# A damped state-space recurrence rewritten in two instructions a step, with its scale moved into the norm rows and another order of work inside a group

## The chip, the core and the metric

The kernel runs on one core of a Trainium2 chip. The metric is device time in microseconds (us): 1580.79 us is the median of three runs before the change (1580.53, 1580.79 and 1588.64). One further execution was taken with the hardware profiler; all rows below are from that one.

## The reference, cut to what matters

The model is one block of three parts: a cross-attention of 1024 tokens on 16 contexts of 1601 keys, a state-space layer, and a small routed feed-forward layer. The change is in the state-space layer. Per head (32 heads, 32 states, width 32) and time step it computes

```python
bc = einsum(value, W_bc);  bc = bc / (sqrt(sum(bc * bc)) + EPS)     # Bz, Bx, Cz, Cx
S = 1.0 / (1.0 + dt * k + dt * dt * A)
z = S * (z - dt * A * s + dt * Bz * u)
s = s + dt * z + dt * Bx * u
y = Cz . z + Cx . s
```

followed by `y = (y + skip * value) * silu(gate)` and a product with `W_out`. Both the kernel before and the kernel after replace the scan over 32x32 states by a 2x2 linear recurrence for each (head, state), whose solutions over time ("planes") turn B and C into two long vectors. The y of a head is then a masked 64x64 matrix (time by time) applied to the values.

## The kernel before, in words

The state-space layer runs in two halves of 8 batches (`hf` 0 and 1); a half has 512 columns (64 time steps by 8 batches) and 8 groups `g` of 4 heads. `G = 8 * hf + g`.

A half does this. TensorE makes the values (L612), VectorE the convolution (L1329), ScalarE the SiLU. In half 0 only, VectorE first computes the step sizes dt and dk from two rows (`params`, L1269 to L1286), TensorE transposes them (L664), and `spread` broadcasts them by matmuls with selection matrices (L637) and ScalarE copies (L992) into `coef`. A coefficient set `u` holds 32 time steps of 4 groups; sets 0 and 1 are needed before group 0, the sets 2, 3, 4, 5 (half 0) and 6, 7 (half 1) are made inside the odd groups 1, 3, 5, 7 and 1, 3. `recur` (L1295 to L1308) steps through the time steps: three VectorE products or sums of 128 or 64 elements a step (L1302, L1304, L1307). Sets 0 and 1 (64 steps) run in one go ahead of group 0; later sets run as chunks of 16 steps, one after each group's vectors: 8 chunks in half 0 and 4 in half 1.

Then the 8 groups. For one group the parts are:

- `bc(g, j)`, j = 0..3: 24 matmuls with 512 columns (L689) into PSUM bank j.
- ScalarE takes each bank twice: the square into the tile `rn` (L1043) and the value into `raw` (L1049); before that it copies the transposed values, `ut` (L1038).
- `ss(g)`: 4 matmuls (8 records) that sum the squares over the 32 states (L699). `norm` on ScalarE: Ln, Exp, Ln, Exp (L1030 to L1034), which makes `rc`.
- SyncE stores `rc` to DRAM (L371), waits, and loads it spread over partitions into the same tile `rn` (L374, four transfers).
- `vectors(g)` on VectorE: `raw *= rn` (L1404) waits for those transfers; seven products and sums of 1024 elements follow (L1407 to L1416), with which `bt` and `ct` are ready.
- `kernels(g)` on TensorE (L728): 128 small matmul records; they wait for `bt` and `ct`. `masked(g)` on VectorE (L1358) takes them out of PSUM; `outputs(g)` on TensorE (L749) applies them to the values; VectorE adds the skip term (L1367).

The order is written out by hand and each engine runs its own list in order. A square of group g waits for L1404 of group g - 1 (semaphore `bc_normed`), because both use `rn`. `raw[j]` waits until the rows of the group before are used (`b_ready`, `c_rows_used`). `values(g)` are the transposes of L709. The functions the diff touches:

## Time and profile before

| | |
|---|---|
| median of 3 runs | 1580.79 us |
| profiled execution: time, span | 1594.4 us, 1592.7 us |
| PE busy | 1352.7 us, 85% of the span |
| DVE (VectorE) busy | 1058.1 us, 66% |
| ACT (ScalarE) busy | 597.6 us, 38% |
| mean granted TensorE clock | 0.901 of full |
| values and parameters, half 0 | 670 to 777 us of the span |
| start-up of the groups, half 0 | 777 to 834 us |
| groups and gate, half 0 | 834 to 1116 us |
| groups and gate, half 1 | 1178 to 1482 us |

The span runs from the first to the last instruction of that execution; its time is 1.7 us longer, and it is 13.6 us above the median of the three runs. Busy shares are averages over stages with different limits, so the prediction reads single stages. In a timeline row the columns are: start (us), duration (us), engine, line, operation, output<-inputs, shapes, count, and in brackets how long the engine sat idle before it and what ended that.

### The profile page before, as it was taken

How to read it: one execution, taken by the hardware profiler on the slowest of the kernel's cores; microseconds unless marked ns; L12 is line 12 of the kernel's file. 1: busy time of each engine (PE TensorE's matmuls, PEld its weight loads, DVE VectorE, ACT ScalarE, POOL GpSimd, SP SyncE). 2: the span in 40 equal slices, each digit the busy share in tenths (PEclk: the TensorE clock that was granted, in tenths of full speed). 3: DMA queues.
4: the chain of work that ended last, by engine and by line, in shares of the span. 5: the costliest groups of instructions: out<-in, count | busy, mean ns of one | idle time of the engine just before them, and what ended most of it. 6: DMA issues, size and time to landing. Idle time of an engine off the chain costs nothing.

```text
span 1592.7 us, 28420 instructions
## 1 busy us (share of the span) xinstructions
PE 1352.7 (85%) x11346; PEld 611.3 (38%) x11346; DVE 1058.1 (66%) x2150; ACT 597.6 (38%) x855; POOL 226.4 (14%) x169
## 2 busy tenths in 40 slices
PE   4489999999999999955859898986788989997778
PEld 2123333333333333322324454443333544453333
DVE  5897667766666676466887787767554777553642
ACT  2524444444554444525423323331343332222320
POOL 5266445554520000000000000000000000000000
PEclk9769899999999999977989998997799998997879
DMA  6178655665552210000222232321113334332101
GB/s 223 62 277 295 236 190 208 214 214 188 188 183 101 104 48 1 1 27 1 80 86 87 87 114 87 117 89 54 53 63 103 114 94 113 113 114 60 57 33 47
DMA packets 52028, 180.09 MB, mean 113 GB/s; under 512 B 6432, under 2 KB 6816, under 8 KB 49888
## 3 DMA queue, kind: packets, MB, share of 16 engines
q1 hardware_dynamic: 51936, 178.80, 33.0%
q8 instruction: 65, 1.06, 0.3%
q14 instruction: 27, 0.22, 0.0%
HBM read 147.32 MB, written 31.46 MB: 112 GB/s over the span
## 4 chain that ended last, share of the span: by engine, by line
PE 62%; DVE 21%; ACT 7%; DMA 4%; issue 4%; SPq 1%; POOL 1%; DVEq 0%; ACTq 0%; POOLq 0%
PE ps L550 13%; PE ps L689 12%; PE ps L507 7%; PE ps L483 6%; PE ps L535 6%; DMA arena<-norm_rows 3%; PE ps L728 3%; PE ps L612 3%; PE ps L818 3%; DVE arena L1307 2%; DVE arena L1302 2%; PE ps L882 1%; PE ps L595 1%; DVE wst L1329 1%; DVE arena L1208 1%
## 5 line engine op out<-in xcount | busy, mean ns | idle before, releaser
L949 ACT ACTIVATE arena<-ps 128x1024 f32<-128x1024 f32 (+1 forms) x208 | 211.4, 1024 | 261.7 <-PE ps L535 260.9
L1203 DVE TENSOR_REDUCE arena<-ps 128x1 f32<-128x400 f32 (+1 forms) x512 | 259.4, 567 | 44.7 <-PE ps L507 44.0
L689 PE MATMUL ps<-arena,wh 128*128 128x512 f16 x1024 | 253.3, 404 | 10.5 <-ACT arena L1020 10.5
L689 PEld LDWEIGHTS ps<-arena,wh 128*128 128x128 f16 x1024 | 103.0, 103 | 159.2 <-issue 47.9
L550 PE MATMUL ps<-arena 128*32 128x256 f32 (+1 forms) x1664 | 139.0, 406 | 26.0 <-ACT arena L949 24.7
L507 PE MATMUL ps<-arena 96*128 96x400 f16 (+1 forms) x512 | 150.4, 363 | 0.2
L535 PE MATMUL ps<-arena 104*128 (+2 forms) x416 | 126.7, 393 | 8.7 <-DVE arena L1208 8.7
L550 PE MATMUL ps<-arena,ones 128*32 128x256 f32 (+1 forms) x1664 | 132.2, 389 | 0.0
L689 PE MATMUL ps<-arena,wl 128*128 128x512 f16 x512 | 121.0, 379 | 0.0
L426 POOL TENSOR_TENSOR wl<-wst,wh 128x1024 f16<-128x1024 f32 x52 | 111.6, 2146 | 4.3
L1404 DVE TENSOR_TENSOR wst<-wst,arena 128x2048 f32<-128x2048 f32 x16 | 36.7, 2292 | 112.5 <-DMA arena<-norm_rows 112.5
L483 PE MATMUL ps<-arena 128*64 128x400 f32 (+1 forms) x512 | 96.8, 522 | 13.1 <-issue 13.1
L1302 DVE TENSOR_TENSOR arena<-arena 128x128 f32<-128x128 f32 x256 | 74.7, 292 | 32.8 <-ACT arena L992 24.3
L1043 ACT ACTIVATE arena<-ps 128x512 f32<-128x512 f32 x64 | 38.3, 598 | 153.3 <-PE ps L689 106.4
L1185 DVE SCALAR_TENSOR_TENSOR arena<-ps,arena 32x401 f16<-32x401 f32 (+1 forms) x64 | 36.5, 571 | 85.0 <-ACT arena L941 84.7
L728 PE MATMUL ps<-arena 32*64 32x64 f32 x2048 | 72.6, 307 | 18.7 <-issue 17.5
L422 POOL TENSOR_SCALAR wh<-wst 128x1024 f16<-128x1024 f32 x52 | 54.7, 1053 | 228.0 <-DMA wst<-in_w 197.2
L507 PEld LDWEIGHTS ps<-arena 96*128 (+1 forms) x512 | 39.6, 99 | 113.8 <-DVE arena L1203 92.7
L1307 DVE TENSOR_TENSOR arena<-arena 128x128 f32<-128x128 f32 x256 | 74.7, 292 | 8.7
L728 PEld LDWEIGHTS ps<-arena 32*64 32x64 f32 x2048 | 66.9, 217 | 28.4 <-issue 24.3
L447 PE MATMUL ps<-ident,arena 128*128 128x128 f32 x112 | 26.0, 389 | 60.7 <-DVE arena L1129 60.6
L689 PEld LDWEIGHTS ps<-arena,wl 128*128 128x128 f16 x512 | 50.1, 98 | 60.4
(209 smaller groups left out, 1787.6 us busy)
## 6 DMA issues: line engine op xcount, KB each, us to landing
arena<-in_ctx SPq DMA_DIRECT2D x16, 3202.0 KB, 11.2
wst<-in_w SPq DMA_DIRECT2D x52, 512.0 KB, 7.0
wh<-w SPq DMA_DIRECT2D x46, 512.0 KB, 3.7
wl<-w SPq DMA_DIRECT2D x46, 512.0 KB, 4.5
arena<-norm_rows SPq DMA_DIRECT2D x64, 256.0 KB, 4.8
w<-wh SPq DMA_DIRECT2D x48, 256.0 KB, 3.6
w<-wl SPq DMA_DIRECT2D x48, 256.0 KB, 5.1
norm_rows<-arena SPq DMA_DIRECT2D x16, 256.0 KB, 2.0
```

What stands on the lines that cost most here:

```text
L422: nc.gpsimd.tensor_scalar(wh[:, d, lo], st, WS, 0.0, ALU.mult, ALU.add).then_inc(s_whi, 1)
L426: nc.gpsimd.tensor_tensor(wl[:, d, lo], st, wh[:, d, lo], ALU.subtract).then_inc(s_wlo, 1)
L483: last = mm(o[64 * r:64 * r + 64, 0:n], wkv[:, c, :], ctx[u][:, c, k0:k0 + n], start=(c == 0), stop=(c == DC - 1))
L507: mm(o[:, 0:n], qs[0:96, bass.ds(b * 1024 + i * P, P)], ks[u][0:96, k0:k0 + n], start=True, stop=True).then_inc(s_item, 1)
L535: last = mm(ps[0:nk, 2 * s + q, :], ks[u][0:104, kt * P:kt * P + nk], qs[0:104, bass.ds(b * 1024 + q * 512, 512)], start=True, stop=True)
L550: last = mm(ps[32 * j:32 * j + 32, 4, 256 * k:256 * k + 256].rearrange("p (c t) -> p c t", c=DC), a, pr[s][0:nk, :].rearrange("p (c j t) - ...
L689: last = mm(bank(j), a[:, c, j % 2, :], b[:, c, :], start=(k == 0), stop=(k == 3 * VC - 1))
L728: last = mm(ps[T * e:T * e + T, 6 + h % 2, col:col + T], one_batch(bt[32 * h:32 * h + 32, j, :], 2 * bp + e), one_batch(ct[32 * h:32 * h + ...
L949: f(pr[s][0:nk, :].rearrange("p (q n) -> p q n", q=2), ps[0:nk, 2 * s:2 * s + 2, :], ACT.Exp, scale=SC).then_inc(s_exp, 1)
L1203: V.tensor_reduce(mxp[:, i, k:k + 1], ps[:, 5 + p % 3, 0:w], AX.X, ALU.max).then_inc(s_itemfree, 1)
L1302: V.tensor_tensor(rm.rearrange("p j (r s) -> p j r s", r=2), p_.unsqueeze(1).to_broadcast([P, 2, 2, NS]), coef[:, 0:2, k, :].unsqueeze(2). ...
L1307: V.tensor_tensor(w[:, :, t + 1, :], rm, sk[:, :, t, :], ALU.add).then_inc(s_rec, 1)
```

## The change: what it does

The recurrence is scaled by the running product of `1 + dk`, so that its matrix has ones on the diagonal. A step becomes: multiply both planes by their coefficient (128 elements), then add the result with its planes exchanged (128 elements). The third coefficient set goes: `coef` has two planes, a `spread` has 4 parts in place of 6. The product itself is computed once in `params` by 6 doubling steps, its inverse by Ln and Exp on ScalarE, and both go into the tile `growth`. The scale is brought back by one product of `rc` with `growth` on VectorE (`scaled`), and the store to DRAM now waits for that. To have each group's rows line up with `growth`, the sums of group g are written to rows 4g to 4g + 3 of each 32 (`head_of` is shifted).

The order inside a group changes too: `spread` moves up, `kernels(g - 1)` moves ahead of `bc(g, 3)`, the copy of `ut` moves behind the first square, and `masked(g)` moves ahead of the determinant and the skip term. In group 0 of half 0, set 1 is now spread after `ss(0)` and after `norm(0)`.

```diff
-        psi_all = [carve(2 * plane + 4 * NS) for _ in range(2)]
+        psi_all = [carve(2 * plane) for _ in range(2)]
...
-        coef = carve(3 * TH * NS).rearrange("p (j t s) -> p j t s", j=3, t=TH)
+        coef = carve(2 * TH * NS).rearrange("p (j t s) -> p j t s", j=2, t=TH)
+        growth = carve(2 * HT).rearrange("p (f t) -> p f t", f=2)
...
-                    sp.wait_ge(s_rc, G + 1)
+                    sp.wait_ge(s_rcs, G + 1)
                     sp.dma_start(rows16, rc).then_inc(s_rout, 16)
...
@@ PE, a group
-                    bc(g, 1)
                     if u is not None:
                         pe.wait_ge(s_utc, NG * hf + g + 1)
                         spread(u, 0)
                         spread(u, 1)
+                    bc(g, 1)
+                    if u is not None:
+                        for m in range(2, 4):
+                            spread(u, m)
                     bc(g, 2)
                     if u is not None:
-                        for m in range(2, 6):
-                            spread(u, m)
-                    bc(g, 3)
-                    if hf == 0 and g == 0:
-                        pe.wait_ge(s_utc, 1)
-                        for m in range(6):
-                            spread(1, m)
-                    if u is not None:
-                        pe.wait_ge(s_bcc, 6 * u + 6)
+                        pe.wait_ge(s_bcc, 4 * u + 4)
                     if g:
                         pe.wait_ge(s_utc, NG * hf + g + 1)
                         kernels(g - 1)
+                    bc(g, 3)
                     ss(g)
+                    if hf == 0 and g == 0:
+                        pe.wait_ge(s_utc, 1)
+                        for m in range(4):
+                            spread(1, m)
...
@@ ACT, ahead of the first spread
+                        act.wait_ge(s_prod, 1)
+                        link(f(prod_inv, prod[:, HB:HB + HT], ACT.Ln))
+                        f(prod_inv, prod_inv, ACT.Exp, scale=-1.0).then_inc(s_inv, 1)
+                        act.wait_ge(s_inv, 1)
+                        for e in range(2):
+                            own = slice(32 * e, 32 * e + 32)
+                            f(growth[0:32, e, :], prod[own, 0:HT], ACT.Copy)
+                            last = f(growth[64:96, e, :], prod_inv[own, :], ACT.Copy)
+                        last.then_inc(s_grow, 1)
...
@@ DVE, params
+                V.memset(prod[:, 0:HB], 1.0)
+                V.memset(growth, 1.0)
+                link(V.tensor_scalar(prod[:, HB:HB + HT], dk, 1.0, None, ALU.add))
+                for k in range(6):
...
+                last.then_inc(s_prod, 1)
+                dve.wait_ge(s_prod, 1)
+                grown, shrunk = y, dk
+                V.tensor_tensor(grown, dt, prod[:, 0:HT], ALU.mult)
+                dve.wait_ge(s_inv, 1)
+                link(V.tensor_tensor(shrunk, dt, prod_inv, ALU.mult))
...
@@ DVE, a step of the recurrence
-                    V.tensor_tensor(rm.rearrange("p j (r s) -> p j r s", r=2), p_.unsqueeze(1).to_broadcast([P, 2, 2, NS]),
-                                    coef[:, 0:2, k, :].unsqueeze(2).to_broadcast([P, 2, 2, NS]), ALU.mult).then_inc(s_rec, 1)
-                    V.tensor_tensor(w[:, 1, t + 1, :].rearrange("p (r s) -> p r s", r=2), q,
-                                    coef[:, 2, k, :].unsqueeze(1).to_broadcast([P, 2, NS]), ALU.mult).then_inc(s_rec, 1)
-                    dve.wait_ge(s_rec, r + 2)
-                    V.tensor_tensor(w[:, :, t + 1, :], rm, sk[:, :, t, :], ALU.add).then_inc(s_rec, 1)
-                    dve.wait_ge(s_rec, r + 3)
+                    V.tensor_tensor(rm.rearrange("p j (r s) -> p j r s", r=2), w[:, :, t, :].rearrange("p j (r s) -> p j r s", r=2),
+                                    coef[:, :, k, :].unsqueeze(2).to_broadcast([P, 2, 2, NS]), ALU.mult).then_inc(s_rec, 1)
+                    dve.wait_ge(s_rec, r + 1)
+                    V.tensor_tensor(w[:, :, t + 1, :], w[:, :, t, :], rm[:, ::-1, :], ALU.add).then_inc(s_rec, 1)
                     dve.wait_ge(s_rec, r + 2)
...
+                def scaled(g):
+
+                    G = NG * hf + g
+                    dve.wait_ge(s_rc, G + 1)
+                    dve.wait_ge(s_grow, 1)
+                    V.tensor_tensor(rc, rc, growth[:, hf, :], ALU.mult).then_inc(s_rcs, 1)
...
@@ DVE, the loop over groups
                 determinant(0)
+                scaled(0)
                 for g in range(NG):
                     vectors(g)
                     chunk(g)
+                    masked(g)
                     if g + 1 < NG:
+                        scaled(g + 1)
                         determinant(g + 1)
                     if g > 0:
                         outputs(g - 1)
-                    masked(g)
```

**TensorE, group 1 of half 0** (an odd group, so it has a `spread`). Its last rows before: `bc(1, 3)` (L689), `kernels(0)` (L728) and `ss(1)` (L699):

```order
L689 MATMUL ps<-arena,wh 128x512 [waits bc_copied]
L689 MATMUL ps<-arena,wh 128x512 x15
L689 MATMUL ps<-arena,wl 128x512 x8
L728 MATMUL ps<-arena 64x64 [waits b_ready,c_ready,ut_copied,coef_ready]
L728 MATMUL ps<-arena 64x64 x31
L728 MATMUL ps<-arena 64x64 [waits kernels_of_two_heads]
L728 MATMUL ps<-arena 64x64 x31
L699 MATMUL ps<-arena,head_of 32x512 [waits norm_log,bc_squared]
```

The same place after the change (L691 is `bc`, L730 `kernels`, L701 `ss`):

```order
L730 MATMUL ps<-arena 64x64 [waits b_ready,c_ready,ut_copied,coef_ready]
L730 MATMUL ps<-arena 64x64 x31
L730 MATMUL ps<-arena 64x64 [waits kernels_of_two_heads]
L730 MATMUL ps<-arena 64x64 x31
L691 MATMUL ps<-arena,wh 128x512 [waits bc_copied]
L691 MATMUL ps<-arena,wh 128x512 x15
L691 MATMUL ps<-arena,wl 128x512 x8
L701 MATMUL ps<-arena,head_of 32x512 [waits norm_log,bc_squared]
```

The 24 matmuls of `bc(g, 3)` stood in front of the instruction that waits for `b_ready` and `c_ready`; they now stand between it and the sum of squares.

**ScalarE, from the end of group 0 to the first `spread` of group 1, half 0.** Before (L1061 to L1063 is the inverse of the determinant, L1038 the copy of `ut`, L1043 a square, L1049 a copy to `raw`, L992 a copy of `spread`):

```order
L1063 ACTIVATE arena<-arena 128x512 [waits act_step]
L1038 ACTIVATE arena<-ps 128x512 [waits value_transposed]
L1043 ACTIVATE arena<-ps 128x512 [waits bc_normed,bc_products]
L1049 ACTIVATE wst<-ps 128x512 [waits b_ready]
L1043 ACTIVATE arena<-ps 128x512 [waits bc_normed,bc_products]
L1049 ACTIVATE wst<-ps 128x512 [waits b_ready]
L992 ACTIVATE arena<-ps 128x2x32x8 [waits coef_broadcast,recurrence_step]
```

After, from the last step of `norm(0)` on (L1045 is that step, L994 a copy of `spread`, L1051 a square, L1055 the copy of `ut`, L1061 a copy to `raw`):

```order
L1045 ACTIVATE arena<-arena 128x512 [waits act_step]
L994 ACTIVATE arena<-ps 128x2x32x8 [waits coef_broadcast,recurrence_step]
L994 ACTIVATE arena<-ps 128x2x32x8 [waits coef_broadcast] x3
L1073 ACTIVATE arena<-arena 128x512 [waits determinant]
L1074 ACTIVATE arena<-arena 128x512 [waits act_step]
L1075 ACTIVATE arena<-arena 128x512 [waits act_step]
L1051 ACTIVATE arena<-ps 128x512 [waits bc_normed,bc_products]
L1055 ACTIVATE arena<-ps 128x512 [waits value_transposed]
L1061 ACTIVATE wst<-ps 128x512 [waits b_ready]
L994 ACTIVATE arena<-ps 128x2x32x8 [waits coef_broadcast,recurrence_step]
```

The copy of `ut` now stands behind the square that waits for `bc_normed` of the group before, and set 1 is copied behind `norm(0)`.

**VectorE, between the last step of a chunk and the next L1404** (group 1 of half 0). Before:

```order
L1307 TENSOR_TENSOR arena<-arena 128x2x64 [waits recurrence_step]
L1391 TENSOR_TENSOR arena<-arena 128x512 [waits inverse_determinant,recurrence_step]
L1392 TENSOR_TENSOR arena<-arena 128x512
L1393 TENSOR_TENSOR arena<-arena 128x512 [waits dve_step]
L1367 SCALAR_TENSOR_TENSOR arena<-arena,skip,ps 128x512 [waits y_products]
L1358 TENSOR_TENSOR arena<-ps,causal 128x1024 [waits y_products,kernel_products]
```

After (L1389 is `masked`, L1382 `scaled`, L1422 to L1424 the determinant, L1398 the skip term):

```order
L1331 TENSOR_TENSOR arena<-arena 128x2x64 [waits recurrence_step]
L1389 TENSOR_TENSOR arena<-ps,causal 128x1024 [waits y_products,kernel_products,recurrence_step]
L1382 TENSOR_TENSOR arena<-arena 128x512 [waits growth_rows,norm_rows]
L1422 TENSOR_TENSOR arena<-arena 128x512 [waits inverse_determinant]
L1423 TENSOR_TENSOR arena<-arena 128x512
L1424 TENSOR_TENSOR arena<-arena 128x512 [waits dve_step]
L1398 SCALAR_TENSOR_TENSOR arena<-arena,skip,ps 128x512 [waits y_products]
```

`masked` moved ahead of the determinant, and `scaled`, for which the store of the norm rows waits, came in behind it.

## Rows read from the trace of the kernel before

**Rows 1.** The page, part 4: shares of the chain that ended last
```profile
PE 62%; DVE 21%; ACT 7%; DMA 4%; issue 4%; SPq 1%; POOL 1%; DVEq 0%; ACTq 0%; POOLq 0%
```

**Rows 2.** Busy time by stretch, both group stages (PE, PEld, DVE, ACT, POOL, clock, DMA)
```profile
834.00:1116.00 282.00, 243.27 (x2456) 126.94 (x2456) 216.76 (x509) 88.27 (x152) 0.00 (x0) 0.90 0.29 90
1178.00:1482.00 304.00, 273.22 (x2616) 139.58 (x2616) 173.99 (x318) 90.19 (x154) 0.00 (x0) 0.90 0.32 98
```

**Rows 3.** Timeline of PE, one group of half 1
```profile
1403.14 1.06 PE L699 MATMUL ps<-arena,head_of 128*32 128x512 f32 x8
...
1409.42 1.39 PE L749 MATMUL ps<-arena 64*32 64x64 f32 x64
...
1411.91 3.63 PE L689 MATMUL ps<-arena,wh 128*128 128x512 f16 x16
...
1427.56 4.60 PE L728 MATMUL ps<-arena 32*64 32x64 f32 x128
1432.08 1.94 PE L699 MATMUL ps<-arena,head_of 128*32 128x512 f32 x8
```

**Rows 4.** Timeline of SP's queue, same group: store of the norm rows
```profile
1407.06 0.32 SPq L371 DMA_DIRECT2D norm_rows<-arena  x1
```

**Rows 5.** Timeline of DVE: L1404, first and last of each half, one between
```profile
834.19 2.28 DVE L1404 TENSOR_TENSOR wst<-wst,arena 128x2048 f32<-128x2048 f32 x1
...
1075.12 2.29 DVE L1404 TENSOR_TENSOR wst<-wst,arena 128x2048 f32<-128x2048 f32 x1 [5.85 <-DMA arena<-norm_rows]
...
1216.23 2.29 DVE L1404 TENSOR_TENSOR wst<-wst,arena 128x2048 f32<-128x2048 f32 x1 [28.14 <-DMA arena<-norm_rows]
...
1416.10 2.29 DVE L1404 TENSOR_TENSOR wst<-wst,arena 128x2048 f32<-128x2048 f32 x1 [10.99 <-DMA arena<-norm_rows]
...
1446.38 2.29 DVE L1404 TENSOR_TENSOR wst<-wst,arena 128x2048 f32<-128x2048 f32 x1 [12.32 <-DMA arena<-norm_rows]
```

**Rows 6.** Timeline of PE: two waits and the matmuls behind them
```profile
836.20 0.61 PE L637 MATMUL ps<-arena,sel_a 96*128 96x256 f16 x2 [17.75 <-ACT arena L1038]
...
837.03 5.57 PE L689 MATMUL ps<-arena,wh 128*128 128x512 f16 x16
...
1457.34 4.62 PE L728 MATMUL ps<-arena 32*64 32x64 f32 x128 [10.99 <-issue]
1461.90 3.59 PE L612 MATMUL ps<-arena,wh 128*128 128x512 f16 x8
```

**Rows 7.** Groups by line and form: xcount, busy us, mean ns, idle before
```profile
L1391 DVE TENSOR_TENSOR arena<-arena 128x512 f32<-128x512 f32 x16 | 11.1, 692 | 0.5
```

**Rows 8.** Timeline of ACT: the first square after L1404
```profile
1418.48 0.60 ACT L1043 ACTIVATE arena<-ps 128x512 f32<-128x512 f32 x1 [5.86 <-DVE wst L1404]
```

**Rows 9.** Timeline of DVE: one step of the recurrence, the next begins
```profile
777.11 0.29 DVE L1302 TENSOR_TENSOR arena<-arena 128x128 f32<-128x128 f32 x1
777.32 0.22 DVE L1304 TENSOR_TENSOR arena<-arena 128x64 f32<-128x64 f32 x1
777.57 0.29 DVE L1307 TENSOR_TENSOR arena<-arena 128x128 f32<-128x128 f32 x1
777.90 0.29 DVE L1302 TENSOR_TENSOR arena<-arena 128x128 f32<-128x128 f32 x1
```

**Rows 10.** Timelines of ACT and DVE: set 1 is copied, its recurrence starts
```profile
803.09 3.25 ACT L992 ACTIVATE arena<-ps 128x512 f32<-128x512 f32 x6
806.45 0.29 DVE L1302 TENSOR_TENSOR arena<-arena 128x128 f32<-128x128 f32 x1 [4.17 <-ACT arena L992]
```

**Rows 11.** Timeline of PE: the wait for the parameters
```profile
748.74 1.23 PE L664 MATMUL ps<-ident,arena 64*64 64x64 f32 x16 [6.51 <-DVE arena L1285]
```

**Rows 12.** Groups by line and form: instructions like those added to the parameters
```profile
L1156 DVE MEMSET sel<- 128x512 uint32 x1 | 0.5, 485 | 0.2 <-DVE ones L1155 0.2
L1469 DVE TENSOR_TENSOR arena<-arena 128x256 f32<-128x256 f32 x1 | 0.4, 425 | 0.0
L983 ACT ACTIVATE arena<-arena 32x512 f32<-32x512 f32 x2 | 1.3, 628 | 0.1
```

More of the change, by code:

```diff
@@ L181, in build @@
         gtmp = bt
+        prod = kk[0:64, 0:HT + HB]
+        prod_inv = d[0:64, 0, :]
         cursor[0] = 0
@@ L373, in _ @@
                     for h in range(4):
+                        row = 4 * (G % NG) + h
                         sp.dma_start(rn[32 * h:32 * h + 32, :, :],
-                                     rows16.rearrange("(j m) t -> m j t", j=4)[h:h + 1].to_broadcast([SN, 4, HT])).then_inc(s_rn, 16)
+                                     rows16.rearrange("(j m) t -> m j t", j=4)[row:row + 1].to_broadcast([SN, 4, HT])).then_inc(s_rn, 16)
             sp.wait_ge(s_yp, 2 * NG)
@@ L630, in spread @@
             def spread(u, m):
-                wait(pe, s_bcc, 6 * u + m - 1)
-                gp, j = divmod(m, 3)
+                wait(pe, s_bcc, 4 * u + m - 1)
+                gp, j = divmod(m, 2)
                 hf, p, th = u // SUB, u // 2 % NPASS, u % 2
@@ L636, in spread @@
                     c0 = (PG * p + 2 * gp + k) * P
-                    last = mm(ps[:, 6 + m % 2, HC * k:HC * (k + 1)], (sel_a, sel_1, sel_1)[j][0:96, c0:c0 + P],
-                              pd[0:96, hf, j % 2, HC * th:HC * (th + 1)], start=True, stop=True)
+                    last = mm(ps[:, 6 + m % 2, HC * k:HC * (k + 1)], (sel_1, sel_a)[j][0:96, c0:c0 + P],
+                              pd[0:96, hf, j, HC * th:HC * (th + 1)], start=True, stop=True)
                 last.then_inc(s_bc, 1)
@@ L698, in ss @@
                     for j in range(4):
-                        last = mm(ps[32 * j:32 * j + 32, 4, :], head_of[:, :], rn[:, j, :], start=True, stop=True)
+                        last = mm(ps[32 * j:32 * j + 32, 4, :], head_of[:, 28 - 4 * g:60 - 4 * g], rn[:, j, :], start=True, stop=True)
                     last.then_inc(s_ss, 1)
@@ L705, in values @@
                     wait(pe, s_kk, G - 1)
-                    wait(pe, s_bcc, 6 if G == 0 else 12)
+                    wait(pe, s_bcc, 4 if G == 0 else 8)
                     for b in range(HB):
@@ L781, in _ @@
                         kernels(g - 1)
+                    bc(g, 3)
                     ss(g)
+                    if hf == 0 and g == 0:
+                        pe.wait_ge(s_utc, 1)
+                        for m in range(4):
+                            spread(1, m)
                 for v in range(VC):
@@ L1012, in _ @@
                     if hf == 0 and v == 0:
+                        act.wait_ge(s_prod, 1)
[7 more added lines that the diff above has]
+                        last.then_inc(s_grow, 1)
                         act.wait_ge(s_dt, 1)
                         f(dtt, ps[:, 0, 0:256].rearrange("p (b h) -> p b h", b=4), ACT.Copy, scale=-1.0).then_inc(s_dtc, 1)
-                        for m in range(6):
+                        for m in range(4):
                             spread(0, m)
@@ L1043, in _ @@
                         f(rn[:, j, :], ps[:, j, :], ACT.Square, scale=UNS).then_inc(s_sq, 1)
+                        if j == 0:
+                            act.wait_ge(s_ut, G + 1)
+                            wait(act, s_yp, G - 1)
+                            f(ut[g % 2], ps[:, 6, :].rearrange("p (b i) -> p b i", b=4), ACT.Copy).then_inc(s_utc, 1)
                         if j < 2:
@@ L1049, in _ @@
                         f(raw[:, j, :], ps[:, j, :], ACT.Copy, scale=UNS).then_inc(s_raw, 1)
-                        if j == 1 and u is not None:
+                        if j == 0 and u is not None:
                             spread(u, 0)
                             spread(u, 1)
-                        if j == 2 and u is not None:
-                            for m in range(2, 6):
+                        if j == 1 and u is not None:
+                            for m in range(2, 4):
                                 spread(u, m)
-                        if j == 3 and G == 0:
-                            for m in range(6):
-                                spread(1, m)
                     norm()
+                    if G == 0:
+                        for m in range(4):
+                            spread(1, m)
                     act.wait_ge(s_det, G + 1)
```

43 lines of the change are left out of this document (21 added, 22 removed).

## The prediction, made before the changed kernel ran

> **What bounds the kernel now.** I read four views. The chain that ended last is 62% TensorE, 21% VectorE, 4% DMA [rows 1]: TensorE holds most of it, but not all. The busy times of the two group stages say that TensorE works 243.3 of 282 us and 273.2 of 304, VectorE only 216.8 and 174.0, at a mean granted clock of 0.90 [rows 2]. So the question is what order and latency do to TensorE, less how much VectorE saves.
>
> The timelines give a loop from group to group. I call V(g) the start of L1404. From the end of `ss` (1403.14 + 1.06 = 1404.20) [rows 3] to the store of the norm rows (1407.06) [rows 4] are 2.86 us of `norm`; from there to V (1416.10) [rows 5] 9.04 us of transfers; together 11.9. From V (1446.38) [rows 5] to `kernels` (1457.34, where TensorE had nothing else to do) [rows 6] are 10.96. `kernels` takes 4.5 (1427.56 to 1432.08), `ss` 1.06 or 1.94, on average 1.5 [rows 3]. The loop is 11.9 + 10.96 + 4.5 + 1.5 = 28.9 us. TensorE's own work for a group without `spread` is four `bc` of (1427.56 - 1411.91) / 3 = 5.2, outputs and values 2.5 (1409.42 to 1411.91), `kernels` 4.5, `ss` 1.5 [rows 3]: 29.4. The two are equal within a microsecond, and V goes from 1416.10 to 1446.38, 30.3 us [rows 5]. TensorE is full only because four `bc` stand beside the latency and none on it.
>
> **The change, part by part.**
>
> *Kernels ahead of bc(g, 3), and `scaled`.* The loop gets two new members: the last `bc`, 5.2, now behind `kernels` and ahead of `ss`; and the product of `rc` with `growth`, 0.69 like L1391 [rows 7] and some 0.06 of hand-over, 0.75. What covers the latency shrinks from four `bc` to three: behind `ss`, TensorE has 5.2 + 2.5 + 5.2 + 5.2 = 18.1 us of work and then waits for `ct`, which comes 11.9 + 0.75 + 10.96 = 23.6 us behind `ss`. That is 5.5 us idle. The period is 23.6 + 4.5 + 5.2 + 1.06 = 34.4 us at full clock. Behind a wait and `kernels` the clock is low: 8 wide matmuls took 3.59 us there [rows 6]; at 5.2 for 24 they would take 1.7 at full clock. Some 1.7 are lost before the clock is back (my estimate from this row; the other row of the group gives 1.9). So 36.1 us for a group without `spread`.
>
> *`ut` behind the first square.* ScalarE runs its list in order, and this square waits for L1404. It starts 2.38 us after V (1418.48 against 1416.10) [rows 8, 5]; the copy of `ut` follows 0.5 later and takes 0.6: V + 3.5. In the groups with a `spread`, TensorE now waits for that copy with all three remaining `bc` queued behind. It gets there 7.7 us behind `ss`, V + 3.5 is 16.2 behind `ss`: 8.4 us idle. From V: 3.5, two spreads at low clock 0.83 (836.20 to 837.03), `bc(g, 1)` 5.2 + 1.94 (16 matmuls took 5.57 behind a long wait, 3.63 else) [rows 6, 3], two spreads 0.4, `bc(g, 2)` 5.2, `kernels` 4.5, `bc(g, 3)` 5.2 and half a microsecond for the clock behind `kernels`, `ss` 1.5, then 11.9 + 0.75: 41.5 us. At full clock throughout it would be 38.1. If all of `bc(g, 1)` and `bc(g, 3)` ran at half clock, the two periods would be about 49.8 and 40.5; I take the values of the rows, and keep those ends for the range.
>
> Half 0 has four such intervals (to V(1), V(3), V(5), V(7)) and three others: 4 x 41.5 + 3 x 36.1 = 274.3, where V(0) to V(7) takes 1075.12 - 834.19 = 240.9 [rows 5]: **+33.4**. Half 1 has two and five: 263.5 against 1446.38 - 1216.23 = 230.15: **+33.4**. At full clock they are +14.7 and +18.1.
>
> That rests on the clock, about 33 us of the 14 intervals together. The Trainium skill ("TensorE: Matmul & The Clock Gate", Part 1) says that for modelling, the ramp penalty is under 1% of a typical kernel span. By that rule it would be at most 16 us in all and my sum 17 us lower. The granted clock here is 0.90 over both group stages [rows 2], a tenth below full even with few waits, so I follow the rows.
>
> *The step.* Before, a step is 777.11 to 777.90, 0.787 us; the second product starts 0.21 behind the first although that takes 0.29, and what waits for a result starts 0.33 behind what made it (777.57 to 777.90) [rows 9]. After: two dependent instructions, 2 x 0.328 = 0.655. A read with exchanged planes isn't in the trace; bounds are 0.22 (the 64-element one) and twice 0.29; I take 0.29, same size and type. A chunk goes from 12.6 to 10.5 us. In the groups it buys nothing: VectorE is through with the chunk and `masked` (under 2.3, half of L1404's width) at about V + 23.7, and norm(g + 1) is done at V + 10.96 + 4.5 + 6.9 + 1.06 + 2.9 = 26.3. It shows at two places. At the end of half 0 `masked(7)` comes a chunk's 2.1 and a skip term's 0.7 earlier: **-2.8**. The other is the start-up.
>
> The Trainium skill ("VectorE: DVE Perf Modes", The DRAIN you can't avoid) says that leaving semaphores out between VectorE instructions gains no time. By that each of the three costs 0.26 and one less would bring twice my gain, some 6 us less in the sum; the start 0.21 behind a 0.29 us instruction [rows 9] speaks against it.
>
> *Start-up of half 0.* Before, set 1 is copied at 803.09, 3.25 us for six, and its 32 steps start at 806.45, 4.17 us after set 0's end [rows 10]. After, 32 steps take 21.0 and end at 798.1 (777.11 + 21.0, the start left where it was); but ScalarE now does norm(0) first: 803.1 + `ss` 1.2 + norm 2.86 + four copies 2.2 = 809.3. Set 1 then runs to 830.3, determinant (three of L1391, 2.1 [rows 7]) and `scaled` 0.7: 833.1. Only there the transfers start, 9.04: V(0) is at 842.2, not 834.19. The norm rows of group 0 used to land under the recurrence; now they are bare. **+8.0**. With a step of 0.94 (upper bound) +17, with 0.5 +3.
>
> *Half 1's V(0)*: `scaled`, **+0.75**.
>
> *Parameters.* TensorE waits 6.51 us for L1285 at 748.74 [rows 11], so all added there counts. Memset of 1024, 2 x 0.485; one product, 0.42; six doublings 6 x (0.425 + 0.035) = 2.8; Ln and Exp on ScalarE with hand-overs 1.4 (0.628 each); the last product 0.7 [rows 12, 7]: 6.3. Two of six copies go, 1.1 [rows 10]. The four copies into `growth` lie beside VectorE's ten remaining instructions. **+5.2** (4 to 7).
>
> **Sum**: 33.4 + 33.4 - 2.8 + 8.0 + 0.75 + 5.2 = +78 us. Against the profiled execution's 1594.4 that is 1672; it lay 13.6 above the median, and I carry the difference to the median: 1580.8 + 78 = **1659 us**.
>
> **Rivals.**
> 1. *The clock falls further.* The waits of 5.5 and 8.4 us are longer than any regular one before. With 3 us more in each of 14 intervals: 1701.
> 2. *`ut` isn't what odd groups wait for*, as if the square were ready. Then all intervals are 36.1: 6 x 5.4 = 32 less, 1627. The order rows and 1418.48 right behind L1404 speak against it.
> 3. *The clock costs as little as the skill's rule has it*: at most 16 us, 1642.
> 4. *Faster: the loop doesn't close, and TensorE stays full.* It is decided at the wait of `kernels(g - 1)`: if the trip of the norm rows took less than 9.0 - 5.5 = 3.5 us, there would be no idle time, `masked` would come early, and the intervals would be the bare work, about 31.5 with `spread` and 30 without: 216 and 213 us, 25 and 17 less, with the other terms +11, so about 1550. Against it: the store is issued at once when norm ends, and 9.04 us pass with VectorE idle 10.99 for it [rows 5].
> 5. *The step doesn't shorten* (exchanged planes cost what is saved): off the path in the groups, 32 exposed steps and a chunk, +6: 1665.
>
> **Chances.** Forecast 0.60; rival 1 0.10; 2 0.10; 3 0.10; 4 0.04; 5 0.06. Range 1630 to 1692: full clock gives +44, 1625, the half-clock end far more than 1692; I leave out rival 4, most of 1 and half of 2. What a measurement can tell is 0.5%, 8 us. Faster 0.04, within 0.02 (only a mix of rival 4 and the added terms), slower 0.94.
>
> **What would show it.** TensorE idle about 5 us ahead of `kernels` (L730) in every group, released by VectorE's `ct`, and about 8 us ahead of the first spread (L639) in odd groups, released by the `ut` copy L1055; V intervals of 41.5 and 36; a step of 0.655; V(0) later by 13 (8 + 5); PE clock below 0.90 in both group stages. It is wrong if `kernels` starts right behind `bc(g, 2)`, or if V intervals stay near 30.

## The result, and the profile after

The changed kernel takes 1680.62 us, the median of four runs (1673.98 to 1683.83); the kernel before took 1583.72 on the same chip (four runs, 1580.53 to 1588.64). The ratio is 1.060, 95% interval 1.057 to 1.064. The forecast was 1659 in a range of 1630 to 1692: direction and range held, and the time came out 22 us above the middle. The profiled execution of after took 1673.98, the fastest of its four.

The page after; parts 1, 4 and 5 (groups: busy us, mean ns of one | idle before it and what ended that):

```profile
PE 1351.3 (81%) x11314; PEld 610.1 (36%) x11314; DVE 1039.3 (62%) x1921; ACT 592.4 (35%) x845; POOL 227.5 (14%) x169
...
PE 60%; DVE 19%; ACT 8%; DMA 8%; issue 3%; SPq 1%; POOL 1%; DVEq 0%; ACTq 0%; POOLq 0%
...
L1382 DVE TENSOR_TENSOR arena<-arena 128x512 f32<-128x512 f32 x16 | 11.1, 692 | 124.0 <-ACT arena L1045 124.0
```

VectorE's work fell by only 19 us (1058 to 1039) although a third of the recurrence's instructions is gone: `scaled` (11.1) and the parameters gave part back. TensorE's work is what it was, in a span 80 us longer. DMA doubled its share of the chain, 4% [rows 1] to 8%: the trip of the norm rows is now on it.

The stage table (busy us of PE, PEld, DVE, ACT, POOL, clock, DMA) cut at the V times, first before and then after: half 0 from V(0) to V(7), the stretch between the halves, half 1.

```profile
834.00:1075.00 241.00, 217.76 (x2196) 113.73 (x2197) 186.00 (x442) 80.24 (x139) 0.00 (x0) 0.92 0.32 96
1075.00:1216.00 141.00, 111.15 (x657) 52.03 (x656) 75.94 (x127) 46.83 (x63) 0.00 (x0) 0.85 0.21 70
1216.00:1446.00 230.00, 217.56 (x2191) 112.55 (x2189) 151.33 (x293) 71.64 (x123) 0.00 (x0) 0.93 0.35 105
```

```profile
834.00:1117.00 283.00, 227.84 (x2204) 116.97 (x2205) 175.43 (x336) 73.98 (x128) 0.00 (x0) 0.86 0.28 85
1117.00:1253.00 136.00, 101.52 (x630) 47.80 (x628) 74.78 (x113) 46.34 (x62) 0.00 (x0) 0.87 0.22 72
1253.00:1527.00 274.00, 227.45 (x2191) 116.02 (x2192) 147.57 (x237) 69.85 (x120) 0.00 (x0) 0.85 0.29 88
```

Half 0 grew by 42 us: TensorE's idle time went from 23.2 (241.0 - 217.8) to 55.2, and the same matmuls took 10.1 us longer while the granted clock fell from 0.92 to 0.86. Half 1 likewise: idle 12.4 to 46.6, work +9.9, clock 0.93 to 0.85.

What TensorE waits for after (line it stands at, releaser, us in all, times, longest):

```profile
PE ps L639 <- ACT arena L1055: 68.2, 6, 28.8
...
PE ps L730 <- DVE arena L1447: 36.3, 8, 6.1
...
PE ps L701 <- ACT arena L1051: 11.0, 16, 0.7
```

The first two are the waits of the forecast: the copy of `ut` ahead of the first `spread` (28.8 once, in the start-up; the other five 7.9 on average, forecast 8.4), and `ct` ahead of `kernels` (8 times, 2.7 to 6.1, on average 4.5; forecast 5.5). The last one nobody had forecast: the last square, 0.69 in each of 16 groups.

The timeline of PE in after, group 2 and the beginning of group 3 of half 0. V(1) was at 876.93, V(2) is at 914.35.

```profile
888.05 4.65 PE L730 MATMUL ps<-arena 32*64 32x64 f32 x128 [5.39 <-DVE arena L1447]
892.63 5.64 PE L691 MATMUL ps<-arena,wh 128*128 128x512 f16 x16
898.11 1.89 PE L691 MATMUL ps<-arena,wl 128*128 128x512 f16 x8
900.69 1.06 PE L701 MATMUL ps<-arena,head_of 128*32 128x512 f32 x8 [0.69 <-ACT arena L1051]
...
908.05 1.38 PE L751 MATMUL ps<-arena 64*32 64x64 f32 x64 [1.01 <-DVE arena L1398]
...
917.88 0.61 PE L639 MATMUL ps<-arena,sel 96*128 96x256 f16 x2 [7.28 <-ACT arena L1055]
...
918.70 6.27 PE L691 MATMUL ps<-arena,wh 128*128 128x512 f16 x16
...
936.81 3.63 PE L691 MATMUL ps<-arena,wh 128*128 128x512 f16 x16
```

The other engines beside it, all of after: VectorE, SyncE's queue and ScalarE.

```profile
904.62 0.69 DVE L1382 TENSOR_TENSOR arena<-arena 128x512 f32<-128x512 f32 x1 [5.13 <-ACT arena L1045]
...
905.34 0.32 SPq L372 DMA_DIRECT2D norm_rows<-arena  x1
...
914.35 2.29 DVE L1435 TENSOR_TENSOR wst<-wst,arena 128x2048 f32<-128x2048 f32 x1 [5.85 <-DMA arena<-norm_rows]
...
916.74 0.60 ACT L1051 ACTIVATE arena<-ps 128x512 f32<-128x512 f32 x1 [7.51 <-DVE wst L1435]
917.23 0.59 ACT L1055 ACTIVATE arena<-ps 128x512 f32<-128x512 f32 x1
```

The loop can be read off. From V(1) 876.93 to `kernels` 11.12 us; `kernels` 4.58; `bc(2, 3)` 892.63 to 900.00, 7.37; the square 0.69; `ss` and `norm` from 900.69 to `scaled` at 904.62, 3.93; `scaled` to the store 0.72; the trip 9.01: 37.42, which is V(2). Each member waits for the one ahead of it, and TensorE's three remaining `bc` don't fill it. VectorE has time left in this loop: it sat idle 5.13 us ahead of `scaled` for ScalarE's norm.

Measured V intervals in the profiled executions:

| | half 0, to V(1) ... V(7) | half 1, to V(1) ... V(7) | sum |
|---|---|---|---|
| before | 35.3 30.5 38.1 30.2 38.3 30.6 37.9 | 36.2 30.6 37.0 31.0 34.4 30.7 30.3 | 471 |
| after | 43.0 37.4 42.9 36.5 43.9 37.4 42.1 | 42.6 37.2 43.0 37.4 37.5 38.0 38.1 | 557 |

### The profile page after: what moved, and what is told of

It reads as the page before. It is cut to its first block, busy times and chain, and to the rows that moved or that the text cites. A ratio compares the mean times of both kernels' runs of the same rounds, so it can differ in the third digit from the quotient of the medians.

```text
span 1672.3 us, 28118 instructions
## 1 busy us (share of the span) xinstructions
PE 1351.3 (81%) x11314; PEld 610.1 (36%) x11314; DVE 1039.3 (62%) x1921; ACT 592.4 (35%) x845; POOL 227.5 (14%) x169
## 3 DMA queue, kind: packets, MB, share of 16 engines
q8 instruction: 65, 1.06, 0.3%
## 4 chain that ended last, share of the span: by engine, by line
PE 60%; DVE 19%; ACT 8%; DMA 8%; issue 3%; SPq 1%; POOL 1%; DVEq 0%; ACTq 0%; POOLq 0%
PE ps L691 13%; PE ps L552 12%; PE ps L509 6%; DMA arena<-norm_rows 6%; PE ps L485 6%; PE ps L537 5%; PE ps L730 4%; PE ps L614 2%; DVE wst L1435 2%; DMA norm_rows<-arena 2%; PE ps L820 2%; PE ps L884 1%; PE ps L597 1%; DVE wst L1353 1%; DVE arena L1220 1%
## 5 line engine op out<-in xcount | busy, mean ns | idle before, releaser
L691 PE MATMUL ps<-arena,wh 128*128 128x512 f16 x1024 | 272.1, 426 | 10.6 <-ACT arena L1031 10.6
L1051 ACT ACTIVATE arena<-ps 128x512 f32<-128x512 f32 x64 | 38.3, 598 | 368.2 <-PE ps L691 254.6
L691 PEld LDWEIGHTS ps<-arena,wh 128*128 128x128 f16 x1024 | 107.2, 108 | 165.3 <-issue 65.1
L691 PE MATMUL ps<-arena,wl 128*128 128x512 f16 x512 | 120.9, 379 | 0.0
L730 PE MATMUL ps<-arena 32*64 32x64 f32 x2048 | 72.8, 309 | 50.4 <-DVE arena L1447 36.3
L485 PE MATMUL ps<-arena 128*64 128x400 f32 (+1 forms) x512 | 97.2, 524 | 13.1 <-issue 13.1
L730 PEld LDWEIGHTS ps<-arena 32*64 32x64 f32 x2048 | 67.3, 217 | 60.5 <-issue 56.3
L1197 DVE SCALAR_TENSOR_TENSOR arena<-ps,arena 32x401 f16<-32x401 f32 (+1 forms) x64 | 36.5, 571 | 84.2 <-ACT arena L943 84.0
L1382 DVE TENSOR_TENSOR arena<-arena 128x512 f32<-128x512 f32 x16 | 11.1, 692 | 124.0 <-ACT arena L1045 124.0
```

The lines of the kernel that those rows point to most:

```text
L485: last = mm(o[64 * r:64 * r + 64, 0:n], wkv[:, c, :], ctx[u][:, c, k0:k0 + n], start=(c == 0), stop=(c == DC - 1))
L691: last = mm(bank(j), a[:, c, j % 2, :], b[:, c, :], start=(k == 0), stop=(k == 3 * VC - 1))
L730: last = mm(ps[T * e:T * e + T, 6 + h % 2, col:col + T], one_batch(bt[32 * h:32 * h + 32, j, :], 2 * bp + e), one_batch(ct[32 * h:32 * h + ...
```

## The experiments

Nine more kernels ran. The number given first is the median; behind it, how far it lies above the kernel before timed on the same chip (after: +96.9). Intervals are those between V times, of the profiled execution.

**1. kernels_last: after, with kernels(g - 1) back behind bc(g, 3).**

```diff
                     bc(g, 2)
+                    bc(g, 3)
                     if u is not None:
                         pe.wait_ge(s_bcc, 4 * u + 4)
                     if g:
                         pe.wait_ge(s_utc, NG * hf + g + 1)
                         kernels(g - 1)
-                    bc(g, 3)
                     ss(g)
```

> The kernel after with one edit: kernels(g - 1) goes back behind bc(g, 3). Loop theory: bc(g, 3) (7.4 us with its slow clock) leaves the loop; what is left is norm to V 12.6, V to ct 11.1, kernels 4.6, ss 1.8 = 30.1 and, where a chunk runs, VectorE's chunk and masked (V + 23.2) in front of scaled, then 0.7 + 9.0 = 32.9. So intervals of V without a spread fall from 37.4 to about 33 with a chunk and 31 to 32 without; odd groups still wait for the ut copy and fall only from 42.9 to about 41. Total 35 to 45 us less than after, about 1640. Rival (the added product, the VectorE queue and the start-up are what costs, the place of kernels is free): intervals stay at 37.4, total within 8 us of after's 1681.

1623.21 us, +36.1, ratio 1.027 (1.021 to 1.033). Groups without a spread went from 37.4 to 32.3 and in the last three of half 1 to 30.0, 30.6, 30.4 (34.4, 30.7, 30.3 before); groups with a spread only from 42.9 to 42.3. In the rows of PE in this kernel (groups 2 and 3 of half 0) `kernels` and `ss` follow without a wait; the copy of `ut` is still waited for, 6.56 us, and `outputs` for the skip term. `ss` takes 1.06 in the group shown, but 1.93 in ten of the fourteen behind `kernels`, as in the last row, and in eight of fourteen before: the clock can be low behind `kernels` with no wait there.

```profile
886.07 4.63 PE L730 MATMUL ps<-arena 32*64 32x64 f32 x128
890.64 1.06 PE L701 MATMUL ps<-arena,head_of 128*32 128x512 f32 x8
...
900.45 1.38 PE L751 MATMUL ps<-arena 64*32 64x64 f32 x64 [3.46 <-DVE arena L1398]
...
910.30 0.61 PE L639 MATMUL ps<-arena,sel 96*128 96x256 f16 x2 [6.56 <-ACT arena L1055]
...
933.92 1.93 PE L701 MATMUL ps<-arena,head_of 128*32 128x512 f32 x8
```

So this move made some 60% of the loss (51 of 86 us in the intervals, 61 of 97 between the medians), more than the 35 to 45 expected, and the other wait is still there.

**2. ut_first: after, with the copy of ut back ahead of the first square.**

```diff
+                    act.wait_ge(s_ut, G + 1)
+                    wait(act, s_yp, G - 1)
+                    f(ut[g % 2], ...).then_inc(s_utc, 1)
                     for j in range(4):
...
-                        if j == 0:
-                            act.wait_ge(s_ut, G + 1)
-                            wait(act, s_yp, G - 1)
-                            f(ut[g % 2], ...).then_inc(s_utc, 1)
```

> The kernel after with one edit: the ut copy goes back ahead of the first square on ScalarE. Theory: TensorE no longer waits 7.3 us for it in odd groups, but the second pair of spreads still waits for ScalarE copies that stand behind b_ready, so an interval with a spread falls from 42.9 to 39 to 40, the others stay at 37.4. Total 16 to 22 us less than after, about 1662. Rival (the wait ahead of the spread is covered by the loop, which then waits at kernels instead): intervals with a spread fall by no more than 1 us, total within 8 us.

1656.64, +69.5, 1.045 (1.039 to 1.051). PE in group 3 of half 0:

```profile
907.02 0.61 PE L639 MATMUL ps<-arena,sel 96*128 96x256 f16 x2 [0.70 <-ACT arena L1049]
...
916.86 0.39 PE L639 MATMUL ps<-arena,sel 96*128 96x256 f16 x2 [1.53 <-ACT arena L994]
...
927.42 6.19 PE L691 MATMUL ps<-arena,wh 128*128 128x512 f16 x16
```

The wait of 7.28 is down to 0.70. Yet the odd intervals fell by only 2.3 on average (42.9 to 40.6, expected 39 to 40): in this group 1.5 us comes back at the second pair of spreads, whose copies stand behind the first square and value copy, and 2.6 in a slow `bc(g, 3)`, 16 matmuls in 6.19 instead of 3.63. In other groups the second pair waits up to 6.7 us. Between the profiled executions the kernel gained 15.3 us (span 1672.3 to 1657.0), between the medians 24: after's profiled run was its fastest, and the intervals (13.8 in sum) side with the profiled pair.

**3. filled_waits: after, with 24 useless matmuls ahead of each of the two waits.** They write to a bank of PSUM that `bc(g, 3)` overwrites afterwards.

```diff
+                        fill(g, 0)
                         pe.wait_ge(s_utc, NG * hf + g + 1)
                         spread(u, 0)
...
+                        if u is None:
+                            fill(g, 2)
                         pe.wait_ge(s_utc, NG * hf + g + 1)
                         kernels(g - 1)
```

> The kernel after with useless work: in each group from 1 on, 24 matmuls of 512 columns into PSUM bank 3 (which bc(g, 3) overwrites later) stand ahead of the first spread (odd groups with one) or ahead of kernels (the others), where TensorE waits 7.3 and 5.4 us now. Clock theory: the granted clock stays high, bc(g, 3) takes 5.2 for 7.4 and bc(g, 1) 5.2 for 7.8, intervals fall to 35.5 and about 40.5, total 20 to 30 us less than after, about 1655. Rival (the clock falls from kernels itself, whose matmuls are small, not from the wait): intervals stay or rise, total 1681 or more.

1667.22, +80.1, 1.052 (1.047 to 1.057). PE around the fill (here L701 is the fill, L738 `kernels`) in groups 2 and 4 of half 0 and in group 5 of half 1, then the stage table of this kernel:

```profile
888.15 5.34 PE L701 MATMUL ps<-arena,wh 128*128 128x512 f16 x24
893.77 4.60 PE L738 MATMUL ps<-arena 32*64 32x64 f32 x128 [0.28 <-DVE arena L1458]
898.31 3.63 PE L691 MATMUL ps<-arena,wh 128*128 128x512 f16 x16
...
970.80 4.64 PE L738 MATMUL ps<-arena 32*64 32x64 f32 x128
975.38 4.68 PE L691 MATMUL ps<-arena,wh 128*128 128x512 f16 x16
...
1422.15 4.63 PE L738 MATMUL ps<-arena 32*64 32x64 f32 x128
...
834.00:1117.00 283.00, 252.34 (x2355) 129.23 (x2356) 176.50 (x337) 73.97 (x128) 0.00 (x0) 0.93 0.29 89
```

With the wait filled, `bc(g, 3)` begins with 3.63 where it took 5.64, and the granted clock of the stage is 0.93, not 0.86. From V(0) to V(7) of both halves TensorE is busy 500.5 us, 14 fills of 5.2 among them; the 428 left are 27 less than after's 454.8. So most of what the clock cost goes with the waits. Not all of it: among the eight groups without a spread `bc(g, 3)` is at full speed in three (24 matmuls in 5.35 us) and takes 6.3 to 6.8 in five, four of which have no wait ahead of `kernels`, as group 4 in the rows. On average it went from 7.12 to 6.14. For the rest the rival, that `kernels` itself lowers the clock, stands; no run separates the two.

The gain, 13 us between medians, 10 in the intervals and 5 in the spans, stayed below the 20 to 30 expected. At least part of that is a fill too long in several groups: in the last one shown `kernels` starts with no wait at all, 12.9 us behind V (1409.23) instead of 11.1.

**4. before_kernels_early: the kernel before, with that one move alone,** kernels(g - 1) ahead of bc(g, 3), three instructions a step, no `scaled`.

> The kernel before with one edit: kernels(g - 1) moves ahead of bc(g, 3); recurrence, scale and all else as before. Loop theory: the loop is 11.9 + 11.0 + 4.6 + 7.4 + 1.8 = 36.7 in every group, for 30.5 without and 37.5 with a spread. About 15 us more in half 0, 26 more in half 1: 1625, 2.6% slower than before. Rival (order is free, the recurrence and its scale cost): within 8 us of 1584.

1640.85, +53.7, 1.036 (1.032 to 1.040): the V intervals sum to 524.9, 53.8 more than before, with the slow step and no other edit. So the order of TensorE in a group alone makes more than half of the loss. It was expected to cost 41. The eight groups without a spread pay 48.7 of it, 6 us each; the six with one, which had room, 5.1 together. PE, two groups of half 0:

```profile
883.84 1.06 PE L699 MATMUL ps<-arena,head_of 128*32 128x512 f32 x8 [0.69 <-ACT arena L1043]
...
909.23 4.65 PE L728 MATMUL ps<-arena 32*64 32x64 f32 x128 [0.69 <-ACT arena L992]
913.80 5.44 PE L689 MATMUL ps<-arena,wh 128*128 128x512 f16 x16
```

The wait of 0.69 for the last square is here too, so it belongs to this move: once `bc(g, 3)` stands directly ahead of `ss`, nothing covers ScalarE's last square. `bc(g, 3)` is slow in all fourteen groups here, 6.2 to 7.8 us for its 24 matmuls, also in those where only 0.69 was waited ahead of `kernels`.

**5. scaled0_early: after, with scaled(0) between set 0 and set 1 on VectorE,** so that the norm rows of group 0 travel under the recurrence again.

```diff
                     recur(0, 0, TH)
+                    scaled(0)
                     recur(1, 0, TH)
...
-                scaled(0)
+                if hf:
+                    scaled(0)
```

> The kernel after with one edit: the product of the norm rows of group 0, half 0, stands ahead of set 1's 32 steps instead of behind them and the determinant. Theory (the first trip of the norm rows is bare in after): V(0) comes right behind determinant, about 8.5 us earlier, all else shifts with it; total 8 to 9 us less than after, 1672. Rival (the trip was hidden by TensorE's own work): V(0) earlier but the total within 3 us of after's 1681.

1664.35, +80.8, 1.052 (1.048 to 1.057). The store is issued at 796.92, and V(0) comes at 821.77 instead of 833.94. Of these 12.2 us, 3.4 are there already at `bc(0, 0)` (767.7 against 771.05), ahead of the edit; from `bc(0, 0)` to V(0) it is 54.1 instead of 62.9, 8.8 less, where 8.5 was expected. The intervals behind it are those of after. The medians differ by more, 16. The 8.8 are more than the 5.7 that the start-up had cost against before: with the shorter step, this order is also better than the one before had.

**6. old_order: two instructions a step, but every order of the kernel before;** `scaled(g + 1)` stands behind `masked(g)` on VectorE, the set 1 spread ahead of ss(0).

> The two-instruction step with its scale, but every engine's order as in before: kernels behind bc(g, 3), spread and the ut copy where they were, set 1 ahead of norm(0), masked behind determinant and skip term, and the scale product behind masked. Theory (the order was the loss, the rewrite is nearly neutral because VectorE's queue now stands ahead of the norm rows): V intervals of about 35 in all groups with a chunk (V + 11 + 10.5 + 4.4 + 0.7 + 9.0), 30 to 31 in the last four; parameters 4.6 more, recurrence of the start-up 8.6 less, the bare first trip up to 8 more. Total 1590 to 1600, 0.3 to 1% slower than before. Rival (the rewrite itself is the loss): above 1640. Rival (the rewrite wins once the order is back): below 1575.

1601.09, +17.5, 1.010 (1.006 to 1.014). Intervals 35.6 34.8 34.9 35.6 36.1 34.8 36.1, then 34.8 36.4 36.3 35.8 30.3 30.6 31.6. All new orders gone, 79 of 97 us are back. What stays, as far as the intervals go, is put at the product on VectorE (experiment 7 tests it), where it stands in line behind the chunk, the determinant, the skip term and `masked`: the groups beside a chunk are at 35 whether they have a spread or not, the last three of half 1, without chunks, at 30 to 32.

**7. pool_scale: old_order, with the product of rc with growth on GpSimd,** which is idle in this stage, and masked(g) right behind the chunk.

```diff
+            for G in range(2 * NG):
+                pool.wait_ge(s_rc, G + 1)
+                if G == 0:
+                    pool.wait_ge(s_grow, 1)
+                nc.gpsimd.tensor_tensor(rc, rc, growth[:, G // NG, :], ALU.mult).then_inc(s_rcs, 1)
```

> Like old_order, but masked stands right behind the chunk, and GpSimd, which is idle there, does the product of the norm rows with growth. Theory: nothing of VectorE stands ahead of the norm rows; the loop is 11.9 + 1.3 + 11.0 + 4.5 + 1.5 = 30.2, TensorE is full again, V intervals 31 without and 34 to 35 with a spread, V(0) about 9 us earlier than in before's order relative to the start of the groups; with the parameters' 4.6 the total is 10 to 20 us below before, about 1570. Rival (GpSimd's product is slow beside VectorE, 3 us or more): intervals 33, total 1595 or more.

1577.66, -5.9, 0.999 (0.996 to 1.002): no difference from before, where 10 to 20 us less was expected. The product takes 1.26 us there, not 0.69, but nothing stands ahead of it. Against old_order it is 23 us less between the medians; in the profiled pair 13.1 are in the intervals, 8.3 between `bc(0, 0)` and V(0), since the first product no longer waits for the recurrence, and 5.4 ahead of `bc(0, 0)`, no effect of the move. PE now waited elsewhere:

```profile
880.83 2.23 PE L756 MATMUL ps<-arena 64*32 64x64 f32 x64 [2.72 <-DVE arena L1395]
...
1323.79 2.08 PE L756 MATMUL ps<-arena 64*32 64x64 f32 x64 [4.33 <-DVE arena L1395]
```

That is `outputs`, released by the skip term (L1395), which stood behind the determinant.

**8. skip_first: pool_scale, with the skip term ahead of masked(g) and the determinant last.**

```diff
                     chunk(g)
+                    if g > 0:
+                        outputs(g - 1)
                     masked(g)
                     if g + 1 < NG:
                         determinant(g + 1)
-                    if g > 0:
-                        outputs(g - 1)
```

> The kernel 'pool_scale' with one more move on VectorE: the skip term of group g - 1 stands ahead of masked(g), and only then the determinant, so that TensorE's outputs wait for masked alone (in pool_scale the wait was 2.72 us, released by the skip term). Theory (what is left between TensorE's work and full is this release): it comes 2.1 us earlier, half of that is kept in each of 14 intervals because the loop through the norm rows (about 29 us) closes behind it, so some 1 us each and 1562 (1555 to 1570). Rival (the loop alone sets the interval of the groups without a spread, 30.1 to 30.9 already): only the odd groups gain, and it is 1572 to 1577, the same as pool_scale. The time before the change is 1583 in these calls.

1565.41, -21.8, ratio 0.988 (0.985 to 0.992): **1.2% below the kernel before, and below after.** PE at the same place:

```profile
881.30 1.39 PE L756 MATMUL ps<-arena 64*32 64x64 f32 x64 [0.70 <-DVE arena L1386]
882.62 1.25 PE L716 MATMUL ps<-ident,arena 128*64 128x128 f32 x16
```

The wait fell from 2.72 to 0.70, and `outputs` itself is fast at once (1.39 against 2.23), as are the transposes behind it. The theory had the size (14 us in the intervals, 456.8 against 470.8; the total of 1565 lies in its 1555 to 1570). The rival had most of the places: the groups with a spread from group 3 on go from 36.9 to 34.0 on average (12 us), those without stay at 31. One is an exception: the interval to V(5) of half 1 goes from 37.1 to 30.5, and the wait of 4.33 shown above is gone there.

**9. both_back: after, with the moves of 1 and 2 undone together.**

> The changed kernel with both moves undone that were tried alone: kernels(g - 1) back behind bc(g, 3), and the copy of ut back ahead of the first square. Scaled, the early spread, masked ahead of the determinant and the late set 1 stay. kernels_last alone gave -57 us, ut_first alone -24. Theory (the two waits stand at different places and add): 1681 - 57 - 24 = 1600, with odd intervals of 39 and the others 32. Rival (with the last bc back in the cover, TensorE gets to the first spread 5 us later and the copy of ut is waited for less, or the early copy also makes room for the work behind it): they overlap, odd intervals 40 to 42, and 1610 to 1623; the 42.4 us of kernels_last speak against it. What is then left to the time before, about 17 us, is scaled (14 x 0.75), the start-up and the parameters.

1609.71, +22.5, 1.016 (1.012 to 1.020). Odd intervals 36.5 to 39.6, the others 30.2 to 32.8, as the theory had them; the median is at the edge of the rival. By the spans of the profiled executions kernels_last gave 53.1, ut_first 15.3, both 69.5: they add. By the medians they gave 60.8, 27.4 and 74.4: they overlap by 14. The V intervals side with adding (50.7, 13.8 and 69.8), so the two waits are two causes; the medians carry the spread of four executions each (up to 17 us from lowest to highest).

## Why the prediction was right, and where its terms were off

The account by stage, profiled execution against profiled execution (V(0) before 834.19 [rows 5], after 833.94):

| step | forecast | measured |
|---|---|---|
| up to TensorE's wait for the parameters | 0 | -9.5 |
| parameters, TensorE's wait for them | +6.3 | +4.55 (wait 11.06 against 6.51 [rows 11]) |
| from there to bc(0, 0), two copies fewer | -1.1 | -1.0 |
| start-up, bc(0, 0) to V(0) | +8.0 | +5.7 |
| half 0, V(0) to V(7) | +33.4 | +42.3 |
| V(7) to V(0) of half 1 | -2.8 + 0.75 | -5.7 |
| half 1, V(0) to V(7) | +33.4 | +43.5 |
| rest | 0 | -0.3 |
| sum | +78 | +79.6, or +89.1 without the first line |

**The sum met the profiled time (1672 against 1674) by luck, by two errors that cancel.** The first line is no effect of the change: the attention stage ahead of it isn't touched, before's profiled execution was 13.6 us above its median, and before_kernels_early, the same as before up to there, comes to that wait 12.6 us earlier than before did. The forecast noticed that and carried the difference to the median, which was right; what was short is the group intervals, 19 us over 14.

**The mechanism held.** Both waits are where they were forecast, released by what was named, with 4.5 and 7.9 us on average; undoing one move took one of them away each time (experiments 1, 2, 9), and one move put into the kernel before brought 54 us (4). Rivals 2 and 4 fell at the same rows: `ut` is waited for, `kernels` doesn't follow `bc(g, 2)` in groups without a spread. Rival 1 had its direction: the intervals are 19 us over the forecast, where it had 42, and only part of the 19 is the clock.

**The terms that were too small: "5.2 + 1.7" and "1.06" in the period of 36.1.** Measured in the group shown above: `bc(g, 3)` 7.37 instead of 6.9 (7.12 on average over the eight groups), and a wait of 0.69 ahead of `ss` that wasn't in the sum at all. The square was overlooked since before the change `kernels` stood between `bc(g, 3)` and `ss` and covered it; the order showed `ss` waiting for `bc_squared`, and that row was read for its place only. 14 times 0.69 is 9.7 of the 19 us, and the trip of the rows, 9.3 on average instead of 9.04, some 3.6. In the odd group shown (V(2) to V(3), 42.9 against 41.5) `bc(g, 1)` took 7.84 instead of 7.14, the square 0.69, and the trip of the rows 9.73 instead of 9.04, while `ss` with `norm` and `bc(g, 3)` were 0.8 cheaper: 3.63 at 936.81. In three of the six odd groups `bc(g, 3)` came fast like that (24 matmuls in 5.36), in the other three slow (7.04), where the forecast had half a microsecond for each.

**The clock.** Read from the first matmul's start to the last one's end, a `bc` at full speed takes 5.35 us. In the eight groups without a spread `bc(g, 3)` took 6.44 to 7.45 (7.12 on average), in the six with one `bc(g, 1)` took 7.19 to 8.00 (7.6), and three of their `bc(g, 3)` 7.04. Above 5.35 that is 33 us, the forecast's figure, 2% of the span. Before, the `bc` in the same stretches were already some 17 above it, so against before TensorE's work rose by less, 20 us in the two halves. The Trainium skill ("TensorE: Matmul & The Clock Gate", Part 1) puts the ramp at under 1% of a typical kernel span; here the measured rows decide against it, and rival 3 with it. Experiment 3 shows that the waits are a cause: filled, they take 27 us off TensorE's own work, and the same `bc(g, 3)` starts at 3.63 per 16. It doesn't show that they are the only one.

**The step.** From after's timeline, set 1's first step:

```profile
801.33 0.29 DVE L1328 TENSOR_TENSOR arena<-arena 128x128 f32<-128x128 f32 x1 [9.33 <-ACT arena L994]
801.66 0.29 DVE L1331 TENSOR_TENSOR arena<-arena 128x128 f32<-128x128 f32 x1
801.98 0.29 DVE L1328 TENSOR_TENSOR arena<-arena 128x128 f32<-128x128 f32 x1
```

0.65 us as forecast, and reading with exchanged planes costs nothing; rival 5 fell. The gap ahead of it, 9.33 us, is set 1 being copied behind norm(0). In after, PE begins `bc(0, 0)` and ScalarE ends the copies at

```profile
771.05 5.00 PE L691 MATMUL ps<-arena,wh 128*128 128x512 f16 x16 [5.28 <-ACT arena L1031]
```

```profile
799.08 2.15 ACT L994 ACTIVATE arena<-ps 128x512 f32<-128x512 f32 x4
```

that is 30.2 us apart, where the forecast had 32.3 (809.3 - 777.0). The 2.1 us between them are most of 8.0 against 5.7, and 1.5 of them is `bc(0, 0)` itself: 5.00 us for 16 matmuls, 6.52 in before's execution, at the same wait of 5.28.

**The end of half 0** gained 5.7, not 2.05. PE at outputs(7), before and then after:

```profile
1100.56 2.24 PE L749 MATMUL ps<-arena 64*32 64x64 f32 x64 [3.13 <-DVE arena L1358]
1102.73 3.60 PE L612 MATMUL ps<-arena,wh 128*128 128x512 f16 x8
```

```profile
1140.53 1.38 PE L751 MATMUL ps<-arena 64*32 64x64 f32 x64 [1.01 <-DVE arena L1398]
1141.84 1.90 PE L614 MATMUL ps<-arena,wh 128*128 128x512 f16 x8
```

From V(7), outputs(7) starts 25.44 us behind (1100.56 - 1075.12) and then 23.36 (1140.53 - 1117.17): 2.1 us, the chunk; the 0.7 of the skip term wasn't had, since `outputs` now waits for just that term [1.01 <-DVE arena L1398]. And with a wait of 1.01 in place of 3.13, the two rows take 3.28 us and not 5.84: 2.6 more, which the forecast left out.

**Settled and open.** TensorE's order makes 54 us alone (4), the `ut` copy 15 to 27 (2), the product on VectorE, in line there, 23 (6 against 7; 13 of it in the intervals; `masked` moved as well between those two), scaled(0) behind set 1 9 (5). What remains open: how much of the slow clock is due to the waits and how much to `kernels`, and why the same stretch is slow in one group and fast in another, as `bc(g, 3)` behind `kernels` without a wait, 3.63 in after at 936.81 and 6.19 in ut_first at 927.42. The early spread and the place of `masked` were never moved by themselves.

## What to carry to other kernels

When a loop of latencies goes round all engines, count what the fullest engine has in hand beside the loop and what stands in it: here a `bc` of 5.2 us moved from beside to within, and cost 6 us in each group without a spread and 1 in those with one (experiment 4), while a sixth less time for the step bought nothing in after's groups, where VectorE waits for the norm. After a move, look at each instruction that is a new neighbour of its producer (the last square and `ss`) and at each copy that now stands behind a wait in its engine's list (`ut`). And put a short product that a store waits for on an engine with nothing in its queue: 0.6 us slower there, and 23 us better between the medians, some 8 of them at the start-up.
